# Dummy matmuls in the head loop of an attention and FFN kernel, with side work and loads reordered

### What is the reference?

```python
# attention, q = layernorm(x), k = v = ctx
log_f_cum = cumsum(log_sigmoid(fg))
D  = exp(log_D - max(log_D))            # log_D: causal, from log_f_cum and ig
C  = (q @ k.T) / sqrt(dh) * D
Cn = C / (maximum(abs(C.sum(-1)), exp(-max_log_D)) + EPS)
x  = x + headnorm(Cn @ v) * ln_scale
# FFN; bitlinear quantises its input per token, its weight by the mean of |w| to -1, 0, 1
h  = silu(bitlinear(z, w1)) * bitlinear(z, w2)      # z = layernorm(x)
x  = x + bitlinear(h, w3)
```

### What does the change do?

Each pair of the loop gets `keep_active(k)`, two matmuls of 384 columns on zeros ahead of its `weighted_values`. `mx`, `res` and some of the small head tensors move into PSUM. The queue gives g's pieces for the first half out behind w2, ahead of v's second half and w3. ScalarE's weight sums, the running maximum, the means of v and the head norm of the first half move to other pairs (`MEANS_AT` 3 to 4, the head norm's last step from k = 5 to k = 6); the weight sums of w3 go to VectorE; the centring of v's second half goes to GpSimd, in blocks; the normaliser loses its reciprocal and some steps. Some `keep_warm` calls move.

```diff
-MEANS_AT = 3
+MEANS_AT = 4
+FLOOR_MAX = 1e18
...
+            load_weight(w1f, w1T, "ld_w1")
+            load_weight(w2f, w2T, "ld_w2")
+            lay_pieces(0)
+            load_v(1)
+            load_weight(w3f, w3T, "ld_w3")
+            lay_pieces(1)
...
             split_g(0)
+            make_kbd(0)
+            pool.wait_ge(s["kbd1_ready"], KG)
             centre_v(0)
             split_g(1)
-            make_kbd(0)
             make_kbd(1)
             pool.wait_ge(s["kbd1_ready"], 2 * KG)
             centre_v(1)
+            centre_v0(1)
...
             lay_maximum(0)
-            for tl in range(HALF // 2, HALF):
-                lay_g(act, 0, tl)
+            weight_sum(0)
             log_forget(1)
-            weight_sum(0)
-            make_kbd(1)
...
+            weight_sum(1)
+            lay_heads(1)
+            decay(0)
+            decay(1)
+            floor_of(0)
+            for k in range(CHUNKS // 2 - 1):
+                decay(2 * k + 2)
+                decay(2 * k + 3)
+                if k == 0:
+                    make_kbd(1)
+                if k == 1:
+                    weight_sum(2)
+                if k == 2:
                     lay_maximum(1)
+                    weight_sum(3)
+                if k == 3:
                     floor_of(1)
                     evacuate_heads(0)
                     square_heads(0)
+                if k == 5:
                     inverse_head_deviation(0)
...
                 if k == 0:
                     running_maximum(1)
                 if k == 1:
+                    split_maximum(1)
+                    bound_floor(0)
+                if k == 2:
                     mean_of_v(1)
+                if k == 3:
+                    last_weight_sums()
                 if k == MEANS_AT:
                     weight_means()
                     normaliser(0)
+                if k == 5:
+                    bound_floor(1)
                     head_variance(0)
+                if k == 6:
                     inverse_scale(0)
                     head_norm(0)
+            clip_weights(0)
+            statistics(0)
...
+            keep_warm(9, 6)
...
             scores(0)
+            keep_warm(6, 6)
             mask_decay(0)
             mask_decay(1)
-            keep_warm(8, 6)
...
+            def keep_active(k):
+
+                if k == 0:
+                    pe.wait_ge(s["floor_ready"], 1)
+                if k == HALF:
+                    pe.wait_ge(s["h_evac"], VBANKS)
+                for _ in range(2):
+                    mm(bank[6][:, P:512], warm[:, 0:P], warm[:, P:512], start=True, stop=True)
...
+                keep_active(k)
                 weighted_values(2 * k)
                 weighted_values(2 * k + 1)
```

More of the change, by code:

```diff
@@ L100, in build @@
         bank16 = [b[:, :].bitcast(F16) for b in bank]
+        gate_bank = (bank[4], bank[7])
+        mx, res = ([b[:, c:c + P] for b in gate_bank] for c in (2 * P, 3 * P))
+        sm = bank[7][:, :].rearrange("p (k n) -> p k n", k=8)
         xs = sb("xs", [P, TILES, E])
@@ L136, in build @@
         gm = sb("gm", [P, 2, P])
-        mx = sb("mx", [P, 2, P])
         nfm = sb("nfm", [P, 2, P])
-        res = sb("res", [P, 2, P])
         gres = sb("gres", [P, 2, P])
@@ L157, in build @@
         sq = sb("sq", [P, NG, DH])
-        sm = sb("sm", [P, 10, NG])
+        ss = sb("ss", [P, 4, NG])
         hn = sb("hn", [P, NG, DH])
@@ L188, in build @@
             wkv_ready gates_ready nabs_ready eab_ready l1p_ready mf_ready fcum_ready g_ready gparts_ready gd0_ready gd1_ready gl0_ready gl1_ready
-            parts_ready nfm_ready nfmT_ready floor_ready vzero_ready vmean_ready vbd0_ready vbd1_ready sel_ready
+            parts_ready nfm_ready nfmT_ready floor_ready floor_bound res_ready n2_ready wabs3_ready vzero_ready vmean_ready vbd0_ready vbd1_ready sel_ready
             mrows_laid mrows_ready L_ready D_ready qk_ready C_ready cv_done h_evac sq_ready lw_ready w_ready sw_ready
@@ L224, in _, with load_v @@
                              ).then_inc(s[f"ld_k{half}"], 16)
-            for half in range(2):
+            def load_v(half):
                 n = slice(half * B * PAIRS // 2, (half + 1) * B * PAIRS // 2)
@@ L228, in _, with load_weight @@
                              ).then_inc(s[f"ld_v{half}"], 16)
+            load_v(0)
             sp.dma_start(lnb[:, :], lnw.partition_broadcast(P)).then_inc(s["ld_ln"], 16)
             sp.dma_start(id16[:, :], ch).then_inc(s["ld_ln"], 16)
-            for wf, wT, name in ((w1f, w1T, "ld_w1"), (w2f, w2T, "ld_w2"), (w3f, w3T, "ld_w3")):
+            def load_weight(wf, wT, name):
                 j = wT.shape[0] // P
@@ L234, in _, with lay_pieces @@
                              wT.rearrange("(j p) n -> p j n", p=P)).then_inc(s[name], 16)
[L235 to L242, removed]
+            def lay_pieces(bh):
+                sp.wait_ge(s["gparts_ready"], bh + 1)
+                sp.dma_start(gd[bh, :, :], gparts[:, bh, :, :].rearrange("r p c -> r (p c)")
+                             ).then_inc(s[f"gd{bh}_ready"], 16)
+                for tl in range(HALF):
+                    lay_g(sp, bh, tl)
+            load_weight(w1f, w1T, "ld_w1")
[4 more added lines that the diff above has]
+            lay_pieces(1)
             for t in range(TILES):
@@ L286, in centre_v, with centre_v0 @@
                 pool.wait_ge(s["vmean_ready"], half + 1)
-                g.tensor_tensor(vbd[S:, n, DV:DV + DH], vs[S:, n, :],
-                                vsum[S:, n].unsqueeze(2).to_broadcast([S, B * PAIRS // 2, DH]),
-                                ALU.subtract).then_inc(s["vbd1_ready"], 1)
-                pool.wait_ge(s["vbd1_ready"], half + 1)
+                for c in range(n.start, n.stop, 2 * PAIRS):
+                    m = slice(c, c + 2 * PAIRS)
+                    last = g.tensor_tensor(vbd[S:, m, DV:DV + DH], vs[S:, m, :],
+                                           vsum[S:, m].unsqueeze(2).to_broadcast([S, 2 * PAIRS, DH]), ALU.subtract)
+                last.then_inc(s["vbd1_ready"], 1)
+                pool.wait_ge(s["vbd1_ready"], half + 1)
+            def centre_v0(half):
+                n = slice(half * B * PAIRS // 2, (half + 1) * B * PAIRS // 2)
+                for c in range(n.start, n.stop, 2 * PAIRS):
+                    m = slice(c, c + 2 * PAIRS)
+                    last = g.tensor_tensor(vbd[0:S, m, 0:DH], vs[0:S, m, :],
+                                           vsum[0:S, m].unsqueeze(2).to_broadcast([S, 2 * PAIRS, DH]), ALU.subtract)
+                last.then_inc(s["vbd0_ready"], 1)
+                pool.wait_ge(s["vbd0_ready"], half + 1)
             def split_g(bh):
@@ L309, in _ @@
             centre_v(1)
-            pool.wait_ge(s["vbd0_ready"], 2)
+            centre_v0(1)
             pool.wait_ge(s["wmean_ready"], 1)
@@ L486, in square_heads @@
                 if bh == 0:
-                    act.wait_ge(s["wabs_ready"], 6)
+                    act.wait_ge(s["wabs_ready"], 4)
                 a.activation(sq[:, :, :], hs[:, :, 0:DH], ACT.Square).then_inc(s["sq_ready"], 1)
@@ L491, in inverse_head_deviation @@
                 act.wait_ge(s["w_ready"], bh + 1)
-                a.activation(sm[:, 7, :], sm[:, 6, :], ACT.Ln).then_inc(s["lw_ready"], 1)
+                a.activation(ss[:, 3, :], ss[:, 2, :], ACT.Ln).then_inc(s["lw_ready"], 1)
                 act.wait_ge(s["lw_ready"], bh + 1)
-                a.activation(sm[:, 8, :], sm[:, 7, :], ACT.Exp, scale=-0.5).then_inc(s["sw_ready"], 1)
+                a.activation(sm[:, 3, :], ss[:, 3, :], ACT.Exp, scale=-0.5).then_inc(s["sw_ready"], 1)
             def floor_of(bh):
@@ L517, in _ @@
             lay_maximum(0)
-            for tl in range(HALF // 2, HALF):
-                lay_g(act, 0, tl)
+            weight_sum(0)
             log_forget(1)
-            weight_sum(0)
-            make_kbd(1)
[L523 to L529, removed]
+            weight_sum(1)
[11 more added lines that the diff above has]
+                if k == 2:
                     lay_maximum(1)
-                if 2 <= c <= 5:
-                    weight_sum(c)
-                if c == 5:
+                    weight_sum(3)
+                if k == 3:
                     floor_of(1)
-                if c == PAIRS + 1:
                     evacuate_heads(0)
                     square_heads(0)
-                if c == PAIRS + 3:
+                if k == 5:
                     inverse_head_deviation(0)
@@ L666, in running_maximum, with split_maximum @@
                     c = slice(b * S, (b + 1) * S)
-                    last = v.tensor_tensor_scan(mx[:, bh, c], gm[:, bh, c], gm[:, bh, c], -3e38, ALU.max, ALU.max)
+                    last = v.tensor_tensor_scan(mx[bh][:, c], gm[:, bh, c], gm[:, bh, c], -3e38, ALU.max, ALU.max)
                 link(last)
[L669 to L675, removed]
+                first = parts[:, bh, 0, :]
```

(78 more changed lines are left out.)

### What does the profiler show before the change?

The page is one execution under the profiler, slowest core; times in us unless marked ns, Lnnn a source line. Parts: engine busy times, 40 slices in busy tenths (PEclk is TensorE's granted clock), DMA queues, the critical chain, the costliest instruction groups (busy, mean ns, idle before and its releaser), DMA issues.

```text
span 125.3 us, 3115 instructions
## 1 busy us (share of the span) xinstructions
PE 101.6 (81%) x1240; PEld 60.3 (48%) x1240; DVE 82.5 (66%) x202; ACT 63.3 (51%) x117; POOL 70.2 (56%) x113
## 2 busy tenths in 40 slices
PE   6979459879399999999999793497666759898891
PEld 2438245237184857584949630231221426555670
DVE  0277993139365140499673707979899998989961
ACT  0415930398794204713126072337642587979940
POOL 8800229058032009980499996904788665787770
PEclk9999985599965555555555558657985999999999
DMA  2999999101000000000000000000000000011123
GB/s 53 348 337 400 405 393 295 23 0 40 15 0 5 3 0 5 0 5 0 3 5 0 5 0 0 0 0 0 0 0 3 0 0 5 0 42 42 42 84 126
DMA packets 6641, 8.40 MB, mean 67 GB/s; under 512 B 1484, under 2 KB 5324, under 8 KB 6628
## 3 DMA queue, kind: packets, MB, share of 16 engines
q1 hardware_dynamic: 5812, 7.78, 17.6%
q10 hardware_dynamic: 816, 0.44, 1.4%
HBM read 6.97 MB, written 1.25 MB: 66 GB/s over the span
## 4 chain that ended last, share of the span: by engine, by line
DVE 25%; POOL 24%; PE 19%; DMA 12%; issue 10%; ACT 7%; SPq 1%; ACTq 1%; POOLq 0%; DVEq 0%
DMA xs<-x 6%; DMA gd<-gparts 5%; POOL x L346 5%; PE bank L937 5%; PE bank L993 4%; POOL vs L321 4%; DVE kbd L841 3%; PE bank L1078 2%; PE bank L1093 2%; POOL hw L339 2%; PE bank L947 2%; PE bank L958 2%; POOL w3q L325 2%; POOL w2q L325 2%; DVE fs L854 2%
## 5 line engine op out<-in xcount | busy, mean ns | idle before, releaser
L774 DVE TENSOR_TENSOR C<-bank,D 128x512 f32<-128x512 f32 x16 | 10.4, 686 | 19.2 <-PE bank L937 11.3
L882 PE MATMUL bank<-warm 128*128 128x512 bf16 x60 | 21.3, 518 | 1.2 <-DVE warm L607 1.2
L1093 PE MATMUL bank<-w1q,xqT 128*128 128x512 bf16 x32 | 10.5, 413 | 7.9 <-DVE kbd L841 5.2
L506 ACT ACTIVATE D<-bank 128x512 f32<-128x512 f32 x16 | 9.4, 591 | 13.4 <-PE bank L958 13.4
L993 PE MATMUL bank<-vbd,C 128*64 128x34 f32 x256 | 14.5, 290 | 0.9 <-DVE C L774 0.9
L993 PEld LDWEIGHTS bank<-vbd,C 128*64 128x64 f32 x256 | 13.4, 212 | 3.7 <-issue 2.4
L937 PE MATMUL bank<-qT,kbd 32*64 32x64 f32 x512 | 15.1, 301 | 0.0
L937 PEld LDWEIGHTS bank<-qT,kbd 32*64 32x64 f32 x512 | 13.6, 209 | 0.7 <-issue 0.2
L882 PEld LDWEIGHTS bank<-warm 128*128 128x128 bf16 x60 | 7.2, 125 | 12.7 <-issue 9.0
L579 ACT ACTIVATE sq<-kbd 128x1024 f32<-128x1024 f32 x8 | 8.4, 1056 | 8.8 <-DVE kbd L841 8.8
L346 POOL TENSOR_TENSOR x<-hn,xs 128x256 f32<-128x256 f32 x8 | 6.0, 776 | 10.1 <-DVE hn L717 10.1
(11 more groups left out here) (133 smaller groups left out, 188.4 us busy)
## 6 DMA issues: line engine op xcount, KB each, us to landing
xs<-x SPq DMA_DIRECT2D x2, 512.0 KB, 6.3
kT<-ctxT SPq DMA_DIRECT2D x2, 512.0 KB, 7.5
vs<-vpair SPq DMA_DIRECT2D x2, 512.0 KB, 9.4
w1f<-w1T SPq DMA_DIRECT2D x1, 1024.0 KB, 12.1
w2f<-w2T SPq DMA_DIRECT2D x1, 1024.0 KB, 14.2
w3f<-w3T SPq DMA_DIRECT2D x1, 1024.0 KB, 16.5
out<-C SPq DMA_DIRECT2D x8, 128.0 KB, 1.7
gd<-gparts SPq DMA_DIRECT2D x2, 96.0 KB, 4.1
```

Of the source, the lines that this page charges most:

```text
L774: v.tensor_tensor(C[:, c % 2, :], bank[2 + c % 2][:, :], D[:, c % 3, :], ALU.mult).then_inc(s["C_ready"], 1)
L882: mm(bank[b][:, :], warm[:, 0:P], warm[:, :], start=True, stop=True)
L1093: last = mm(bank[2 * f + n][:, :], xqT[:, i, j * P:(j + 1) * P], w[:, j, f * 512:(f + 1) * 512], start=(j == 0), stop=(j == JE - 1))
```

### How fast was the old version?

| | |
|---|---|
| median of runs | 129.81 us |
| profiled execution, its own time | 127.71 us |
| its span | 125.3 us |
| PE / DVE / ACT / POOL busy | 81% / 66% / 51% / 56% |
| mean granted TensorE clock | 0.768 |
| chain that ended last | DVE 25%, POOL 24%, PE 19%, DMA 12%, issue 10% |

### What happened to the run time?

New time over old: 0.920, so faster.

The kernel after the change takes 117.68 us (median of four runs, 117.01 to 118.73), beside 129.05 us for the kernel before on the same chip: a ratio of 0.920, 95% interval 0.907 to 0.933, faster by 11.4 us. The profiled execution took 117.01 us, its span is 115.1 us, and the mean granted clock rose from 0.768 to 0.911.

The account below looks back on a forecast made before the run. The prediction took the loop to be bound by TensorE at half clock. Full clock and an earlier start gain the head norm's chain 9 us, handed on to an unchanged FFN: 129.8 - 9 gives 121 us, range 115.5 to 129.

Parts of the forecast that it names:

- the earlier start: Ahead of the loop: with 1.5 MB of weights moved behind g's pieces, the first pair starts 3 to 4 us earlier.
- The dummies lengthen the share of each pair in which the array's full width works: In each loop pair: added dummy matmuls keep TensorE at full clock, costing some 0.4 to 0.5 us for two.
- The clock fell when TensorE idled between pairs 1 and 2 and never came back by this loop's own work: Early in the loop: with side work taken out of the first pairs, the full clock was held likelier to stay.
- The pair, 3.9 us by estimate: In the loop at full clock: mask, decay, values, scores and two dummies take 3.9 us, where a pair took 5.94.
- VectorE's work: In each loop pair: VectorE's two products and side work take some 3.9 us and just fit in.
- The head norm of the first half: Moved from pair 5 to pair 6: ends near 52 us, with a start near 23.5 and 3.9 us a pair.
- the sum's main term: Chain from the head norm through GpSimd's residual of the first half and the weights quantised behind it: gains 9 us.
- the sum: Whole kernel: 129.8 us less the 9 us gained by the head norm's chain gives 121 us.
- the end of the FFN: Behind the loop: the FFN is unchanged and takes over the chain's gain of 9 us.
- The way to the other side: In the loop: dummies don't hold the clock, a pair takes 6.8 us, time about 135 us; slower at 0.18.

### Why the prediction came true, and for which reason

The main cause of the measured 11.4 us is TensorE's clock in the loop, kept by taking out one wait of TensorE, not by the dummy matmuls. Before, ScalarE did a PSUM copy and a weight sum between the decays of chunks 2 and 3; TensorE waited 1.57 us there (32.8 to 34.4 us, in pair 1), its clock fell from full to half at about 35 us, and stayed there to the loop's end, with pairs of 5.93 to 6.46 us in place of 3.75 to 4.09. Moving only ScalarE's side work in the kernel before brought it from 129.3 to 121.5 us. Putting a wait of 1.8 us back into the kernel after brought it from 117.7 to 132.2 us, and to 130.0 without the dummies. The second part is the earlier start: with the old order of the loads the kernel after took 123.0 us in its profiled execution, 5.4 more, at full clock in the loop.

- The forecast time, 121 us, was 3.3 us too high, and the range (115.5 to 129) holds 117.68.
- "The dummies lengthen the share of each pair in which the array's full width works": this step failed as a reason. Without the dummies the kernel takes 116.3 us, at full clock from the first scores to the eighth; with them alone, the kernel before takes 131.7 us, 2% more than without. They cost 0.33 us a pair at full clock and 0.64 at half.
- "The clock fell when TensorE idled between pairs 1 and 2 and never came back by this loop's own work" (the idle time lies inside pair 1): this was the cause, and the runs bear it out. The prediction named it last, as a reason for confidence beside the dummies, where it was the whole reason. So that the forecast came true owes something to luck: by its own words dummies that don't hold the clock meant about 135 us. They don't hold it, and the time was 117.7, because the same change also took out the wait.
- The pair, 3.9 us by estimate, measured 3.91 in the mean of the loop (3.75 to 4.09). VectorE's work, put at "some 3.9 us a pair" that "just fit in", left it more room: it waited 0.47 to 2.04 us before the product of each of pairs 1 to 6.
- The earlier start, 3 to 4 us by estimate, measured 4.7: the first product of VectorE starts at 23.10 us in place of 27.84. The pieces of g reach DRAM in 2.60 us in place of 6.64, which is 4.0 of it.
- The head norm of the first half was put at 52 us and ended at 51.67; GpSimd's residual starts 9.4 us earlier than before, at 51.74. This was the sum's main term, 9 us.
- What the sum lacked is the second half's head norm: VectorE's statistics behind it start at 78.03 in place of 89.15 us, 11.1 earlier. The normaliser's steps take 0.22 to 0.47 us each in place of 0.45 to 0.70, there is no reciprocal, and GpSimd waits 2.7 us for it in place of 4.8. Nor is the end of the FFN the same: its last tiles hand on only 10.2 us. By the trace TensorE waits 3.34 us there, until 86.87, and its matmuls from about 88 to 91 us run at half clock; before the change it waited 1.99 us at that place and they ran at full clock.
- Of the 3.3 us that the forecast missed, 0.8 lies in the time of before, 129.8 in the sum and 129.05 beside the kernel after. How the rest divides was not measured.
- The way to the other side was priced well: a lost clock with dummies was put at 135 us and measured 132.2. But it was tied to the wrong condition; in this loop a wait decided whether the clock was lost, not the dummies.

What each part gives alone doesn't add up: ScalarE's order alone keeps the clock only until VectorE's long normaliser makes a wait of 2.33 us in pair 5. So the shorter and later placed normaliser of the change belongs to the same cause, by the trace; it was not tried alone. How the rest divides among VectorE's and GpSimd's other moves is open.

### What carries over to other kernels?

Where TensorE is busy throughout at half clock, look at what it did just before the clock fell: here one wait of 1.6 us, caused by side work of another engine between two steps that TensorE reads, cost some 8 us behind it. Take such waits out (side work behind the pair's last step, where there is slack) before adding dummy work, and try the kernel without the dummies: in the medians they cost 1.4 to 2.2 us here, and they neither kept the loop's clock nor brought it back. To prove a cause of this kind, put the wait back, and check in the trace that TensorE really waits: 2.3 us of side work put back made no wait at all, 4.4 us made one of 1.8.

### What did the runs show of the hardware?

The clock at half is stable under work that looks full. In the kernel before PE is busy in every stretch from 36 to 68 us at a granted 0.50, and with a wait of 1.8 us put back into the kernel after the same holds, with two dummies a pair. The Trainium skill's page "TensorE: Matmul & The Clock Gate", section "What's actually happening", says that the clock is set by how busy TensorE has been recently; the traces here disagree where that is read as the busy share of a profile, since this loop of small matmuls never got the clock back by itself. It came back in the kernel before with rows of 128x128 matmuls of 512 columns alone (at about 24.9 us, just behind eight of them, and at 76.1 us, in the last of ten).

The same loop holds the full clock once it has it. The same page of the Trainium skill, section "Loop structure matters more than you think", sets matmuls back to back against a long wait that lets TensorE go cold; here the traces agree, with waits much shorter than its example: 1.57, 1.80, 2.13 and 2.33 us inside the loop were each enough, with the pair's light matmuls on both sides. The fall came inside the wait in the last two, and 0.8 and 2.0 us after its end in the first two.

The length of the wait alone doesn't decide it. Just ahead of the loop, followed by six warming matmuls, TensorE waited 1.44 to 1.67 us for the pieces of g in four kernels (1.67 in the kernel before with the dummies added), and the clock was full behind each of these waits; behind one of 5.54 us it was not. Earlier, 2.66 us at 14 us, with the nine warming matmuls there taken out, left it full, while behind 2.95 us at the same place in the kernel before it fell at about 18.1 us. What of the work around a wait decides this was not tried.
